# A local product of linear attention: one width of stationary operand for its four blocks

**Trace summary.** One profiled execution on the slowest core, in us unless ns is written; L12 is line 12 of the kernel. 1 busy time (PEld: TensorE's weight loads), 2 busy tenths in 40 slices (PEclk: granted clock), 3 DMA queues, 4 the chain that ended last, 5 costly groups with the idle time before them and its releaser, 6 DMA issues. The chain is left out here.

```text
span 2846.7 us, 52441 instructions
## 1 busy us (share of the span) xinstructions
PE 2587.8 (91%) x16740; PEld 1707.8 (60%) x16740; DVE 1940.2 (68%) x4731; ACT 1554.0 (55%) x4655; POOL 1547.8 (54%) x1623
## 2 busy tenths in 40 slices
PE   3899999999999999999999999999984899979882
PEld 2566666666666666666666666666653444447761
DVE  5677667767777776777777767767754777747661
ACT  4566556656665555666566555656543333237661
POOL 3556545655655565566556545655521566646563
PEclk9899999999999999999999999999996999989996
DMA  4500000000000000000000000000002222339986
GB/s 170 187 1 16 1 31 1 16 31 1 1 16 31 1 16 30 2 1 16 31 1 2 15 31 1 1 31 1 1 1 108 95 70 78 129 113 280 261 232 149
DMA packets 65355, 156.78 MB, mean 55 GB/s; under 512 B 13367, under 2 KB 14647, under 8 KB 64256
## 3 DMA queue, kind: packets, MB, share of 16 engines
q1 hardware_dynamic: 48624, 132.91, 13.7%
q0 software_dynamic: 16384, 16.33, 3.2%
q10 hardware_dynamic: 80, 4.19, 0.4%
HBM read 120.31 MB, written 81.40 MB: 71 GB/s over the span
## 5 line engine op out<-in xcount | busy, mean ns | idle before, releaser
L407 ACT ACTIVATE prob<-score_ps,neg_max 128x512 f32<-128x512 f32 (+3 forms) x512 | 271.8, 531 | 289.9 <-DVE neg_max L570 260.0
L284 POOL TENSOR_TENSOR parts<-qk,rope 128x640 f32<-128x640 f32 x128 | 197.0, 1539 | 368.7 <-issue 312.1
L801 PE MATMUL out_ps<-prob_t,val 128*128 128x512 f32 (+3 forms) x1024 | 305.8, 442 | 14.0 <-ACT prob_t L413 13.1
L774 PE MATMUL score_ps<-kr_t,qr_t 128*128 128x512 f16 (+3 forms) x1536 | 284.7, 301 | 13.0 <-ACT prob L407 11.2
L578 DVE TENSOR_SCALAR prob<-prob,inv_sum 128x512 f32<-128x512 f32 (+3 forms) x512 | 272.6, 532 | 18.0
L801 PEld LDWEIGHTS out_ps<-prob_t,val 128*128 128x128 f32 x1024 | 186.9, 192 | 129.4 <-issue 64.5
L449 ACT ACTIVATE soft<-qk,neg_top 128x128 f32<-128x128 f32 x640 | 247.1, 387 | 5.6 <-DVE neg_top L592 2.1
L570 DVE TENSOR_REDUCE neg_max<-score_ps 128x1 f32<-128x512 f32 (+3 forms) x512 | 236.9, 482 | 7.2 <-PE score_ps L776 0.8
L313 POOL TENSOR_TENSOR decay<-keys 128x512 f32<-128x512 f32 x128 | 134.0, 1047 | 166.6 <-DVE keys L620 166.6
L847 PE MATMUL qkv_ps<-wq_high,x_t_high 128*128 128x512 f16 x512 | 195.7, 382 | 15.8 <-DVE wkv_low L518 15.8
L322 POOL TENSOR_TENSOR k_dec<-decay,keys 128x512 f32<-128x512 f32 x128 | 163.1, 1274 | 68.8 <-ACT decay L465 68.8
(11 more groups left out here) (280 smaller groups left out, 7733.7 us busy)
## 6 DMA issues: line engine op xcount, KB each, us to landing
held_expert_w<-in_L_ffn_W_gate_dram SPq DMA_DIRECT2D x32, 512.0 KB, 5.1
held_expert_w<-in_L_ffn_W_up_dram SPq DMA_DIRECT2D x32, 512.0 KB, 6.5
held_expert_w<-in_L_ffn_W_down_dram SPq DMA_DIRECT2D x32, 512.0 KB, 7.6
rows<-const_empty_dram SPq DMA_DIRECT2D x1, 10560.0 KB, 39.0
e_xg<-rows SPq DMA_DIRECT2D x32, 330.0 KB, 4.6
x_in<-_attn_hidden_states_dram SPq DMA_DIRECT2D x8, 1024.0 KB, 5.6
x_acc<-_attn_hidden_states_dram SPq DMA_DIRECT2D x8, 1024.0 KB, 5.3
x<-x_acc SPq DMA_DIRECT2D x8, 1024.0 KB, 4.4
```

Source lines behind the costliest of these rows:

```text
L284: nc.gpsimd.tensor_tensor(parts[:, 1, :].rearrange("p (h d) -> p h d", d=HALF), qk[:].rearrange("p (h d) -> p h d", d=HALF), rope[:, i, 1: ...
L407: nc.scalar.activation(prob[:, i % 2, 0:w], score_ps[i % 2][:, 0:w], ACT.Exp, bias=neg_max[:, j:j + 1], accum_out=row_sum[:, j:j + 1]).the ...
L774: nc.tensor.matmul(score_ps[i % 2][:, 0:w], qr_t[p][:, q_, h, i * P:(i + 1) * P], kr_t[p][:, k_, 0:w], start=(n == 0), stop=False)
L801: nc.tensor.matmul(out_ps[:, j * P:SEQ], val[p][:, j, :], prob_t[:, j, j * P:SEQ], start=(j == 0), stop=False, skip_group_check=True)
```

**Old kernel.**

| | us |
|---|---|
| median of 3 runs | 2853.81 |
| lowest, highest | 2852.21, 2853.92 |
| the profiled execution | 2849.18 |
| its span, first to last instruction | 2846.7 |
| TensorE busy in the span | 2587.8 (91%) |
| VectorE busy | 1940.2 (68%) |
| ScalarE busy | 1554.0 (55%) |
| GpSimd busy | 1547.8 (54%) |
| line 901 on TensorE, busy, 1024 records | 177.7 |
| line 322 on GpSimd, busy, 128 instructions | 163.1 |

**Reference program.**

```python
# softmax attention with rotary embedding, causal
y = softmax(mask(rope(q) @ rope(k).T / sqrt(128))) @ v
# gated linear attention: qs, ks are softmaxes of q, k over the 128 features,
# gl = log_sigmoid(k) / 16, one gate per feature and token
S_t = S_(t-1) * exp(gl_t)[:, None] + ks_t[:, None] * v_t[None, :]
o_t = qs_t @ S_t
out = 0.5 * y + 0.5 * o
```

**Patch.** All four matmuls of a local product take 128 stationary columns. For that `k_dec` is set to zero once, at the start, in the columns past each block's keys, and GpSimd writes only the columns up to the block's end, in four instructions where there was one. The rows of the result past the block's keys are now zeros.

```diff
@@ decayed_keys (GpSimd) @@
-                nc.gpsimd.tensor_tensor(k_dec[:], decay[:, 0:NSUB * P].rearrange("p (c s) -> p c s", s=P),
-                                        keys[:, 0:P].unsqueeze(1).to_broadcast([P, NSUB, P]), ALU.mult).then_inc(k_dec_ready, 1)
+                for s in range(NSUB):
+                    m = SUB * (s + 1)
+                    ins = nc.gpsimd.tensor_tensor(k_dec[:, s, 0:m], decay[:, s * P:s * P + m], keys[:, 0:m], ALU.mult)
+                ins.then_inc(k_dec_ready, 1)
@@ head (GpSimd) @@
+                for s in range(NSUB - 1):
+                    nc.gpsimd.memset(k_dec[:, s, SUB * (s + 1):P], 0.0)
@@ chunk_local (TensorE) @@
                 for s in range(NSUB):
                     m = SUB * (s + 1)
-                    ins = nc.tensor.matmul(tr_ps[0][0:m, :].rearrange("p (h t) -> p h t", t=P)[:, :, m - SUB:m],
-                                           k_dec[:, s, 0:m], q_dec[:, :, m - SUB:m], start=True, stop=True)
+                    ins = nc.tensor.matmul(tr_ps[0][:].rearrange("p (h t) -> p h t", t=P)[:, :, m - SUB:m],
+                                           k_dec[:, s, :], q_dec[:, :, m - SUB:m], start=True, stop=True)
                 ins.then_inc(local_done, 1)
```

**Effect.** The kernel now needs 0.92% less time.

The changed kernel took 2826.49 us (median of 4 runs, 2823.61 to 2830.47) beside 2853.01 of the kernel before on the same chip: ratio 0.9908, 95% interval [0.9891, 0.9925]. Predicted were 2827.2 and faster. The profiled execution took 2826.91 us (span 2824.5), 22.3 less than that of before.

What follows compares the result with a forecast made beforehand. VectorE was taken to bound the sections after the first two products, TensorE after the third. Savings of 25.4 and 1.2 make 26.6 us: 2849.18 becomes 2822.6, plus 4.6 to the median gives 2827.2 us; range 2812 to 2846.

Steps and rivals of the forecast that it cites:

- The stalls of 32, 64 and 96 columns: TensorE's local product: with one width nothing empties the array, so it takes 0.89 us instead of 1.30, 0.41 less.
- The slower rival: Local products on the path: the wider weight loads of 192 ns show, +20 us, 2874; chance 4%.
- the rival that the stalls belong to the moving operand's access: Local product: stalls stay, coming from the moving operand's four-by-32 access or the factor wait; no gain, 2854; 9%.
- GpSimd: Decayed keys: one 512-column product of 1.27 us becomes four taking 1.42, +0.15 us, with no cost to the kernel's time.
- First and second product: nothing: In each unit, their 0.41 us saving is lost because TensorE waits longer at the features for VectorE's softened keys.
- The third-head units, 1.2 us: Exception after the first product: 0.17 us of slack at the features lets 0.17 through in 7 of 8 units.
- Third and fourth product: all: In each of 31 units, the full 0.41 us of both products arrives, 25.4 us together.
- the distance at the features would fall to near 0.2 after the third: Sign: from VectorE's softened keys to TensorE's features start, the distance after the third product falls from 0.59 us.
- The one-product rival: The third product's share is lost too, at the features; only one product's 12.7 us arrives, 2841; chance 8%.
- The sum: Whole kernel: 25.4 us from third and fourth products plus 1.2 from third-head units, 26.6 us less.
- the wide range: Whole kernel: the range for 8 in 10, 2812 to 2846 us.
- rival 1: All four local products of each unit arrive, 50.8 us less, 2803; chance 7%.

Runs made afterwards that it cites:

- e1: Kernel before with only TensorE's part: all four matmuls take 128 stationary columns, GpSimd keeps its one product; 2825.93 us, ratio 0.9899.
- e5: Changed kernel with stationary widths 96, 96, 96 and 128 in the local product; 2825.54 us, ratio 0.9906 to the kernel before.
- e6: Changed kernel with stationary widths 64, 64, 128 and 128 in the local product; 2848.38 us, ratio 0.9992 to the kernel before.
- e2: Changed kernel with the old widths 32, 64, 96, 128 on TensorE, so only GpSimd's four pieces and the zeros remain; 2854.34 us, ratio 0.9999.
- e4: Changed kernel with 128 columns only in the first and second product of each unit, old widths in the others; 2854.42 us, ratio 0.9999.
- e9: Changed kernel, three exchanges: VectorE copies keys before normalising; TensorE turns queries before features; diagonals and ScalarE's copy of the past go earlier; 2842.34 us, ratio 0.9966.
- e11: Kernel before (four widths, one GpSimd instruction) with the same three exchanges as e9; 2865.47 us, ratio 1.0054.
- e7: Kernel before with VectorE's gate and softened keys moved ahead of the second normalisation; 2903.70 us, ratio 1.0181.
- e8: Changed kernel with VectorE's gate and softened keys moved ahead of the second normalisation; 2876.18 us, ratio 1.0084 to the kernel before.
- e12: Changed kernel with only two exchanges: VectorE copies keys before normalising, TensorE turns queries before features; 2792.90 us, ratio 0.9796 to the kernel before.
- e3: Changed kernel with 128 columns only in the third and fourth product of each unit, old widths in the others; 2824.19 us, ratio 0.9891.

**Why the prediction was right.**

*The stalls of 32, 64 and 96 columns.* Right: 0.89 us per product as worked out, loads of 193 ns hidden, no late start. e1 shows that this is the whole gain, e5 and e6 that it is the change of width class and not the width that costs. The slower rival (loads that show) is out: the pace stayed 0.112. So is the rival that the stalls belong to the moving operand's access, which is the same in all runs.

*GpSimd.* 1.416 us for 1.42 estimated, no price (e2). The decayed keys were still there ahead of TensorE.

*First and second product: nothing.* Right in the sum (e4, and e9 to e11 in another order), mostly wrong in the place. I had the whole 0.41 waited for at the features. By starts, 0.25 of the first product's and all of the second's stand at `attend`, for ScalarE's copy, a wait that the trace of before already had (0.18 in the row shown, 13.1 us in all) and that I had not read. The nothing came out right for a wider reason than the one given: both waits hang on VectorE's part of a loop, 7.26 us that begin with TensorE's turned queries and end with the softened keys, and the product lies beside it. That the round takes 13.68 us in both kernels shows this. e7 and e8 don't test it, since their move made the loop longer; in e12 TensorE's part of the loop is 0.45 us shorter, and the rounds are 0.47 shorter.

*The third-head units, 1.2 us.* Wrong, the one term that failed. The slack was there: from the features ahead of the first product to those behind it these units shortened by 0.15, near the 0.17 that I counted. But the next section (f1-p2) took it back: it grew by 0.04, where the other units have 0.09 less, and the unit shrank by the same 0.84 as the others. I had read a slack at one line in one execution and not followed what waits next.

*Third and fourth product: all.* Right (e3): 0.42 measured for 0.41. That the distance at the features would fall to near 0.2 after the third was wrong on the safe side: it is 0.55, because VectorE's line 661 had waited for this very product and moved up with it. The one-product rival had thus less ground than I gave it.

*The sum.* 26.6 predicted, 26.5 between the medians. That the two agree to 0.1 is luck: the interval goes from 21 to 31 us, and the parts were off by 1.2 less from the third heads and 0.6 more from 0.42 instead of 0.41. The lower end of the wide range, 2812, lies nearly two thirds of the way from the forecast to rival 1 (2803), not a third, as the prediction says; nothing hung on it.

**What to carry to other kernels.**

Where small matmuls of rising stationary width stand between full ones, pad them to one width class (here 96 and 128 columns were one class, 64 and 32 others), and look for idle "issue" ahead of weight loads to find such places. Before counting a saving, ask for every occurrence what TensorE does next and who is last there: half of this one was lost to a loop through VectorE. Where an engine stands in a wait, look for independent work two calls further down in its own order: two such exchanges gave here about as much again as the change itself (58.8 - 26.5 = 32.3 us, each against its own runs of before), while pulling the late instruction forward made it worse.

**What had not been expected of the hardware.**

A VectorE instruction that starts beside one of GpSimd's f32 products can take more than three times as long (the gate: 0.28 us free, 0.95 beside one), so on VectorE the order decides which call pays.

The 2.2 us in the stage came from the granted clock. In the first head's units TensorE waits 0.56, 0.67 and 1.03 us shortly after each other; behind that, `attend` ran mostly at half the clock (1.2 GHz) in three of eight such units before and in one after. It then took some 4.1 us instead of 2.42, and the unit was 1.0 to 1.3 us longer. The row from the first of these units of the kernel before, and then the windows over that place, before and after (PEclk is the third figure from the end):

```profile
107.58 4.12 PE L801 MATMUL out_ps<-prob_t,val 128*128 128x512 f32 x8 [1.03 <-ACT prob_t L413]
```

```profile
107.50:111.00 3.50, 3.42 (x6) 1.86 (x7) 3.43 (x7) 3.03 (x15) 2.06 (x3) 0.57 1.50 483
```

```profile
107.90:111.40 3.50, 3.44 (x19) 2.63 (x20) 3.43 (x7) 3.32 (x16) 2.05 (x3) 1.00 1.29 402
```

The waits ahead are the same in both kernels, so which units fall is not settled here. The last unit, routing and experts, whose instructions are the same in all three, took 758.1 us of the span before, 763.6 after and 760.3 in e12; part of the spread between executions lies there.
